# Turning three of four sets of token tiles by the DMA crossbar instead of TensorE

### Which function is being tuned?

```python
x = x + 0.5 * ffn(layernorm(x), W)       # absmax-quantised tokens times ternary weight
x = x + attn(layernorm(x), Wq..Wo)       # gated linear attention, 16 heads of 128
x = x + 0.5 * ffn(layernorm(x), W)

def ffn(x, weight):
    alpha = max(mean(abs(weight)), eps)
    w_q = clip(round(weight / alpha), -1, 1)
    beta = max(max(abs(x), axis=-1) / 127, eps)
    x_q = clip(round(x / beta), -127, 127)
    return (x_q @ w_q.T) * alpha * beta

def attn(x, Wq, Wk, Wv, Wg, Wo, gamma, beta):
    q, k, v = x @ Wq.T * K**-0.5, x @ Wk.T, x @ Wv.T
    g = log_sigmoid(x @ Wg.T)
    # per head, over the tokens: S = S * exp(g) + k v^T ;  y = q S
    return layernorm(y, gamma, beta) @ Wo.T
```

### What does the change do?

The sets A and L of slabs 1 to 7 and C of all slabs are turned by DMA transposes (`dma_start_transpose`), one for each tile of 128 x 2048, issued by SyncE behind the weight loads of certain units. A and L of slab 0 and all Y sets stay on TensorE. The 1536 of A and C is taken off by a second VectorE pass over nb, in place; xT of A and C holds half precision and is read so by the matmuls. VectorE waits, before it writes a tile of nb, for the transfer or the transposes that read it last.

```diff
+        XT = [count(f"turned{t}") for t in range(TPS)]
...
+        def nb_read(kind, g, t):
+
+            i = nb_sets.index((kind, g)) if (kind, g) in nb_sets else 0
+            if i == 0:
+                return None
+            k, gg = nb_sets[i - 1]
+            return TD.of("turn", k, gg, 7) if k == "Y" else XT[t].of(k, gg)
...
+            def cross(kind, g, t):
+
+                e.wait_ge(*VD.of("nb", kind, g, t))
+                e.dma_start_transpose(out=xTof(g)[:].rearrange("p (ic s) -> p ic s", s=SLAB)
+                                      [:, :, t * 128:(t + 1) * 128], in_=nbt(t)
+                                      ).then_inc(*XT[t].up(kind, g, by=16))
+
+            def crossings(done):
+
+                (kind, g), b = done
+                if kind == "H" and g + 1 < NSL and 10 <= b <= 13:
+                    cross("A", g + 1, b - 10)
+                if kind == "P1" and g > 0 and b == 3:
+                    cross("L", g, 0)
+                if kind == "P4" and g + 1 < NSL and b == 0:
+                    cross("L", g + 1, 1)
+                if kind == "P4" and g + 1 < NSL and b == 1:
+                    cross("L", g + 1, 2)
+                    cross("L", g + 1, 3)
+                if kind == "P4" and b == 3:
+                    for t in range(1 if g + 1 < NSL else TPS):
+                        cross("C", g, t)
+                if kind == "V" and g > 0 and b == 0:
+                    cross("C", g - 1, 1)
+                if kind == "V" and g > 0 and b == 1:
+                    cross("C", g - 1, 2)
+                    cross("C", g - 1, 3)
...
                 if done[0][0] == "P5":
                     store(done[0][1], done[1], 3)
+                else:
+                    crossings(done)
...
                         open_bank(phase, k)
+                        if k < TPS and (kind == "C" or (kind in "AL" and g > 0)):
+                            e.wait_ge(*XT[t].of(kind, g))
...
                 for t in tiles:
+                    read = nb_read(kind, g, t)
+                    if read is not None:
+                        e.wait_ge(*read)
                     e.tensor_scalar(nbt(t).bitcast(F16), xs(g, t), sf[kind][:, t:t + 1], cb[kind][:, t:t + 1],
-                                    ALU.mult, ALU.add).then_inc(*VD.up("nb", kind, g, t))
+                                    ALU.mult, ALU.add).then_inc(*VD.up("nbu", kind, g, t))
+                for t in tiles:
+                    e.wait_ge(*VD.of("nbu", kind, g, t))
+                    e.tensor_scalar(nbt(t).bitcast(F16), nbt(t).bitcast(F16), -MAGIC, None, ALU.add
+                                    ).then_inc(*VD.up("nb", kind, g, t))
...
-                    if g + 1 < NSL and h in TA:
-                        for i in TA[h]:
-                            turn("A", g + 1, i)
...
-                    fat(("P4", g), "Y", later("L", g + 1, 6))
-                    fat(("V", g + 1), "L", later("C", g, 8))
+                    fat(("P4", g), "Y")
+                    fat(("V", g + 1), "L")
...
-                if kind in "AC":
-                    e.activation(dst[:, i * 1024:(i + 1) * 1024], pT[ti % 2][:].bitcast(F16), ACTF.Identity,
-                                 bias=mmag[:]).then_inc(*SD.up("pT", ti))
+                if kind == "A":
+                    e.copy(dst[:, i * 1024:(i + 1) * 1024].bitcast(F16), pT[ti % 2][:].bitcast(F16)
+                           ).then_inc(*SD.up("pT", ti))
```

More of the change, by code:

```diff
@@ L162, in emit @@
         one1 = sb("one1", 1, F32, 4)
-        mmag = sb("mmag", 1, F32, 4)
         onesf = sb("onesf", 128, F32, 4)
@@ L253, in first_tile @@
             return g % NSLAB == 0 and t == 0
-        TA = {11: (0,), 12: (1,), 13: (2, 3), 14: (4, 5), 15: (6, 7)}
+        nb_sets = []
+        for g in range(NSL):
+            nb_sets += [("A", g + 1), ("Y", g), ("L", g + 1), ("C", g)]
+        nb_sets = [s for s in nb_sets if s[1] < NSL]
+        def nb_read(kind, g, t):
[4 more added lines that the diff above has]
+            return TD.of("turn", k, gg, 7) if k == "Y" else XT[t].of(k, gg)
         blk = ctx.enter_context(nc.Block())
@@ L272, in store @@
                             in_=ost[:, t * 512:(t + 1) * 512]).then_inc(*OD[t].up(g, b, by=16))
+            def cross(kind, g, t):
[22 more added lines that the diff above has]
+                    cross("C", g - 1, 3)
             for n in range(NU + 3):
-                done = units[n - 3] if n >= 3 else (("", 0), 0)
+                done = units[n - 3] if n >= 3 else (("none", 0), 0)
                 if done[0][0] == "P5":
@@ L340, in turn @@
                 nonlocal ti
-                half = kind in "AC"
+                half = kind == "A"
                 if i == 0:
@@ L359, in open_bank, with fat @@
                     e.wait_ge(*emptied(*before))
-            def fat(phase, kind, after):
+            def fat(phase, kind, after=None):
                 g = phase[1]
-                xt = xTof(g)
+                xt = xTof(g)[:].bitcast(F16) if kind in "AC" else xTof(g)[:]
                 for b in range(4):
@@ L372, in fat @@
                         open_bank(phase, k)
+                        if k < TPS and (kind == "C" or (kind in "AL" and g > 0)):
+                            e.wait_ge(*XT[t].of(kind, g))
                         for ic in range(NB):
-                            if k == 0 and ic % 2 == 0:
+                            if k == 0 and (kind == "Y" or (kind in "AL" and g == 0)) and ic % 2 == 0:
                                 e.wait_ge(*SD.of("xT", kind, g, ic // 2))
@@ L382, in fat @@
                             TD.note("unit", n)
-                        after(k)
+                        if after is not None:
+                            after(k)
             def post(g, h):
@@ L464, in tail @@
                     turn("Y", g, k - 8)
[L466 to L473, removed]
             e.wait_ge(*CL.of("all"))
@@ L479, in _ @@
             e.matmul(pA[:, 0:1], onesf[:], acc1[:], start=True, stop=True).then_inc(*TD.up("alpha"))
-            fat(("P1", 0), "A", nothing)
+            fat(("P1", 0), "A")
             for i in range(8):
                 turn("L", 0, i)
-            fat(("V", 0), "L", nothing)
+            fat(("V", 0), "L")
             for g in range(NSL):
@@ L492, in _ @@
                         tail(g, k)
[L493 to L496, removed]
+                    fat(("P4", g), "Y")
+                fat(("P5", g), "C")
         @blk.vector
@@ L717, in _ @@
             e.memset(one1[:], 1.0).then_inc(*VD.up())
-            e.memset(mmag[:], -MAGIC).then_inc(*VD.up())
             e.memset(onesf[:], 1.0).then_inc(*VD.up("init"))
@@ L842, in heads @@
                         rstd("A", g + 1)
-                    if g + 1 < NSL and h in TA:
-                        for i in TA[h]:
-                            turned("A", g + 1, i)
             def tail(g, k):
@@ L855, in tail, with values @@
                     turned("Y", g, k - 8)
-            def values(g, after):
+            def values(g):
                 for k in range(16):
@@ L862, in values @@
                            ).then_inc(*SD.up("ev", ("V", g), k))
-                    after(k)
-            def nothing(k):
-                pass
             e.wait_ge(*VD.of("init"))
@@ L883, in _ @@
                 turned("L", 0, i)
-            values(0, nothing)
+            values(0)
             for g in range(NSL):
@@ L890, in _ @@
                     rstd("L", g + 1)
-                    for i in range(8):
-                        turned("L", g + 1, i)
                     rstd("C", g)
[L895 to L898, removed]
+                    values(g + 1)
                 else:
                     rstd("C", g)
-                    for i in range(8):
-                        turned("C", g, i)
     return nc, {name: c.at for name, c in counts.items()}
```

### What did one profiled run look like?

How to read it: one execution, slowest core, us unless ns; L and a number is a source line. 1 busy time by engine, 2 the same in 40 slices (tenths; PEclk the granted TensorE clock), 3 DMA queues, 4 the chain that set the end, 5 groups by cost and what they waited for, 6 DMA issues and landing times.

```text
span 3608.1 us, 51919 instructions; the slowest of 8 cores (3595.5 to 3608.1 us)
## 1 busy us (share of the span) xinstructions
PE 3414.4 (95%) x19426; PEld 1691.7 (47%) x19426; DVE 1999.8 (55%) x3732; ACT 875.4 (24%) x1441; POOL 33.3 (1%) x66
## 2 busy tenths in 40 slices
PE   0788899999999999999999999999999999999988
PEld 0243444445544454445544455444554445444544
DVE  4816656177642876248661686428762486614663
ACT  4022221123221332213311232212322133212320
POOL 0000000000000000000000000000000000000000
PEclk9989999999999999999999999999999999999989
DMA  7599978563346433463335533364334634344423
GB/s 212 167 189 216 214 197 245 175 172 132 141 149 192 147 141 140 154 202 137 138 140 176 176 139 141 140 193 157 141 141 149 204 127 152 140 163 158 143 97 117
DMA packets 66115, 582.40 MB, mean 161 GB/s; under 512 B 7392, under 2 KB 7424, under 8 KB 27984
## 3 DMA queue, kind: packets, MB, share of 16 engines
q1 hardware_dynamic: 57600, 520.12, 40.5%
q0 software_dynamic: 8272, 58.97, 10.7%
HBM read 553.89 MB, written 83.89 MB: 177 GB/s over the span
## 4 chain that ended last, share of the span: by engine, by line
PE 82%; DMA 8%; DVE 6%; issue 2%; ACT 1%; SPq 1%; DVEq 0%; ACTq 0%; POOLq 0%
PE pj L376 48%; PE pj L442 28%; DMA ring<-wh 4%; PE pT L350 3%; DMA s_h<-ring 2%; DMA fw<-fw 1%; SPq L266 1%; PE pP L416 1%; DVE bnA L552 1%; PE pT L391 1%; PE pY L426 1%; PE pA L399 1%; DVE S L659 1%; PE pY L429 1%; DVE ring L580 1%
## 5 line engine op out<-in xcount | busy, mean ns | idle before, releaser
L376 PE MATMUL pj<-ring,xT 128*128 128x512 bf16 x8192 | 1815.0, 381 | 35.1 <-DVE ring L580 32.0
L442 PE MATMUL pj<-xT,ring 128*128 128x512 bf16 x6144 | 1375.6, 382 | 41.2 <-DMA ring<-wh 41.2
L376 PEld LDWEIGHTS pj<-ring,xT 128*128 128x128 bf16 x8192 | 795.1, 98 | 960.7 <-issue 52.1
L442 PEld LDWEIGHTS pj<-xT,ring 128*128 128x128 bf16 x6144 | 591.8, 98 | 730.2 <-issue 63.4
L775 DVE SCALAR_TENSOR_TENSOR ost<-pj,coC,res 128x512 f32<-128x512 f32 x128 | 96.1, 751 | 710.1 <-PE pj L376 710.1
L594 DVE TENSOR_TENSOR_SCAN Cs<-rest_s,lsg 128x512 f32<-128x512 bf16 x128 | 156.2, 1220 | 259.3 <-ACT lsg L831 259.3
L828 ACT ACTIVATE lsg<-pj 128x512 f32<-128x512 f32 x128 | 76.4, 597 | 839.8 <-PE pj L442 791.1
L588 DVE SCALAR_TENSOR_TENSOR res<-pj,coA,res 128x512 bf16<-128x512 f32 x128 | 95.9, 749 | 190.8 <-PE pj L376 190.8
L833 ACT ACTIVATE E<-Dl 128x512 bf16<-128x512 f32 x128 | 80.6, 629 | 374.6 <-DVE sm L603 371.3
L350 PE MATMUL pT<-idenh_s,nb 128*128 128x128 f16 x1024 | 80.6, 230 | 82.0 <-DVE nb L543 74.7
L588 DVE SCALAR_TENSOR_TENSOR res<-pj,res 128x512 bf16<-128x512 f32 x128 | 88.3, 690 | 122.0 <-PE pj L376 121.8
(11 more groups left out here) (108 smaller groups left out, 2331.8 us busy)
## 6 DMA issues: line engine op xcount, KB each, us to landing
ring<-s_h SPq DMA_DIRECT2D x112, 1536.0 KB, 6.6
ring<-s_f SPq DMA_DIRECT2D x60, 2048.0 KB, 8.1
ring<-s_v SPq DMA_DIRECT2D x28, 2048.0 KB, 7.8
ring<-s_o SPq DMA_DIRECT2D x28, 2048.0 KB, 7.8
out<-ost SPq DMA_DIRECT2D x128, 256.0 KB, 4.4
ring<-wh POOLq DMA_DIRECT2D x16, 1536.0 KB, 22.8
s_h<-ring SPq DMA_DIRECT2D x16, 1536.0 KB, 20.5
fw<-fw SPq DMA_DIRECT2D x16, 1024.0 KB, 36.4
```

Source lines behind the costliest of these rows:

```text
L376: mm = e.matmul(bank(phase, k)[:], xt[:, ic * SLAB + t * 128:ic * SLAB + (t + 1) * 128], ring[n % 3][:, ic * 512:(ic + 1) * 512], start=ic ...
L442: mm = e.matmul(bank(phase, 3 * h + j)[:], ring[n % 3][:, ic * 384 + j * 128:ic * 384 + (j + 1) * 128], xt[:, ic * SLAB:(ic + 1) * SLAB], ...
```

### How long did it take before?

| | |
|---|---|
| median of 3 runs | 3613.42 us (3609.04 to 3667.52) |
| profiled execution, its own time | 3609.64 us |
| its span | 3608.1 us |
| PE busy | 3414.4 us (95%) |
| DVE busy | 1999.8 us (55%) |
| ACT busy | 875.4 us (24%) |
| DMA, mean | 161 GB/s |
| chain of waits | PE 82%, DMA 8%, DVE 6%, issue 2% |
| chain, by line | PE pj L376 48%, PE pj L442 28%, PE pT L350 3% |
| granted TensorE clock, cores 0 to 7 | 0.984 to 0.988 |

### What did the forecast say?

TensorE, busy 95% of the span, was taken as the bound. 3613 - 79 (transposes) + 3 (second pass, start) + 5 (second pass, slabs) + 8 (slab 0 waiting) = 3550 us, 8 times in 10 between 3525 and 3700.

### What happened to the run time?

Run time went down by 1.2%.

The changed kernel takes 3568.39 us (median) against 3611.23 us of the kernel before: ratio 0.9882, 95% interval 0.9852 to 0.9913. It is faster by 1.2%, some 43 us.

A forecast was written before the change was run, and what follows sets the result against it.

The forecast's parts named there:

- no clear case for or against 2%: Whole kernel: faster by over 2% (below 3541 us) 0.36, within 2% 0.36, slower by over 2% 0.28.
- the main term: TensorE's stream: 176 groups of eight transposes removed at 0.45 us each, 79 us saved.
- two costs: VectorE's second pass, 3 us at the start and 5 us over the slabs; new waiting in slab 0, 8 us.
- ScalarE's 180 us less of work: ScalarE's copies go too, but that engine is 24% busy, so this buys nothing.
- the slack: SyncE's queue: loads asked for two units ahead; takes up to about 9 us per crossing, priced at about 2 us.
- The forecast's rival: Crossings hold queue or SyncE some 15 us, TensorE waits some 60 us a slab, about 4000 us; slower by over 2%: 0.28.
- The second pass: VectorE among the heads, nearly full, TensorE already waiting 1.62 us once: 5 us added over the slabs.
- The 3 us: Start of the kernel: four tiles of the second VectorE pass, where TensorE waits for them, cost about 3 us.
- 8 us of new waiting: Slab 0, where cast loads and write-backs fill the queues: 8 us allowed for crossings.
- The end: Last slab: transposes with their ScalarE copies give way to four crossings one behind another, about even.

### Why was the prediction right, and where its terms were off?

The forecast was 3550 us with 3525 to 3700 as its range, and no clear case for or against 2%; measured are 3568 us, 1.2% faster. The direction and the main term were right, two costs were put too small: 16 us were added for them in all, 33 to 36 were paid.

**The main cause.** The kernel is faster since TensorE, busy 95% of the time, no longer does 176 groups of eight transposes, each of which moved the start of the next bank of wide matmuls by 0.45 us (from 3.45 to 3.90 us). The forecast took this as 79 us. Its 3.45 is the step between the starts; 55.42 us over 16, from which it says it comes, is 3.46, and that changes nothing. In P4 and V (attention output and values) of the six middle slabs, where 96 of these groups stood, the whole of it is there: 705.9 us became 662.1. With the transposes put back beside the crossings and ScalarE's copies left out, these phases were again at 705.9 us and the kernel at 3631.62 us, slower than the 3611.4 us of the kernel before. So it is TensorE's time, and ScalarE's 180 us less of work are worth nothing that these runs show, as forecast.

**Outside slab 0 the DMA transposes fit into the slack, as forecast.** The forecast put such a crossing at about 2 us of the queue by its size and the slack at about 9 us each. One lands 9.5 us after its issue and holds SyncE, the engine that issues it, for 6.7 us in the median: three times the price, and still under the slack. In the middle slabs TensorE (core 3) still waits for no load and no turned tile, and without all crossings of the first ffn's tokens the heads phases there stay as they are (1117.1 against 1118.3 us). The forecast's rival, in which crossings outrun the two units of weights that are asked for ahead and the kernel takes 4000 us, did not come. In the Trainium skill, "Advanced Engine Details and Errata", section "X-Bar Transpose (TRN2)", such transfers are as fast as ordinary ones, with 350 to 400 GB/s expected. This case's trace does not agree: on core 3 the DMA engine time of SyncE's queue grew from 40.5% of 3608.1 us to 50.1% of 3552.3 us, that is by 318 us for 46.15 MB more, or 145 GB/s (167 GB/s on core 0), with what the weight loads lost beside them counted in; before, the same queue moved 520.12 MB in 1461 us of engine time, 356 GB/s. Even four crossings by themselves, at the end of the program, land about 2.5 us apart, 0.52 MB each, which makes 210 GB/s. The measurement decides.

**The second pass was mis-sized.** The forecast gave 5 us to the second VectorE pass over the slabs, and saw that TensorE waits for VectorE among the heads, in one wait of 1.62 us; over the middle slabs there were six, 10.0 us in all. It gave no working for the 5 us. The heads of slabs 1 to 6 should have gained 21.6 us and gained 7.9, so 13.7 were lost. With the pass left out they took 11.2 us less, TensorE's wait for VectorE's masked scores (the tile Asb) went from 20.0 us (12 times) back to 10.6 (6 times), and the kernel took 3550.61 us. So the pass costs 11.2 us there: TensorE met a late VectorE once more in each slab. The other 2.5 us are nearly all in the heads of slab 2, beside a short stretch at half clock. The 3 us that the forecast allowed for the pass at the start were not seen (256.7 us before, 255.7 after, to the first head).

**Slab 0 was mis-sized.** The forecast allowed 8 us of new waiting there. Slab 0's heads and the phases from there to the heads of slab 1 should have gained 10.8 us and lost 7.5, a cost of 18.3 us. The step that was wrong is that a crossing was priced as an entry in the queue: it also holds SyncE, up to 27.55 us behind a write-back of weights, so that the next weight loads are issued late. TensorE waited 11.5 us in place of 3.2 for the first load of P1(1), the first ffn of slab 1, and 3.7 in place of 0 for the first load of V(1), the values of slab 1, a wait that the profile puts down to VectorE (core 3; the others have 7.9 to 12.0 and 3.4 to 5.3 us). The clock was granted at half for 18.8 us in this part against 3.4 before, worth up to 7.7 us, as an estimate, since work at half clock takes twice its time. These together, up to 20 us, are of the size of the cost. With the eight crossings of slab 0 left out, the load of P1(1) was issued at 466 in place of 481 us, both waits were gone, the half clock fell to 10.2 us, and the kernel took 3552.15 us. Over the phases that was 10.8 of the 18.3 us. With those of the first ffn left out and the others kept it was 3.8 us: the wait for V(1)'s load stayed.

The last 7.5 us no run isolates. Three parts can be named: the half clock was still 6.8 us longer than before the change (up to 3.4 us); with the transposes put back, slab 0's heads grew by 1.9 of the 3.6 us, so about 1.7 us were never there to be gained; and leaving out the second pass gave 1.3 us. These are estimates, and the heads of slab 0 took 228.8 to 232.8 us over the cores already before the change.

**The end** was forecast as even and is: the gap before the last P5 went from 18.2 to 14.5 us on core 3 (after it, until the first crossing has landed), and the last P5 then runs 1.5 us longer. With the second pass left out this end was 2.7 us shorter.

The sum, by the phase medians: -79.2 + 13.7 (heads) + 18.3 (slab 0) + 2.0 (end, against the 3.6 taken out there) - 0.6 + 0.9 (P4 and V; P5) - 1.0 (start) = -45.9 us, against -45.7 us between the spans of the median cores. That 3568 us is inside the range owes something to the range's width, since both costs were over twice what was allowed.

### What carries over to other kernels?

When TensorE bounds the kernel, the distance between the starts of two banks with and without the small work between them is a good price for that work: it held in the P4 and V phases of six slabs, where TensorE waited for nothing else, and gave less in the heads, where it did (17.0 of 21.6 us). Then ask of what replaces it which in-order engine it stands on: a pass of 0.7 us a tile on VectorE, which is 146 of 185 us busy in a heads phase and which TensorE already waits for there, cost 11 us in the steady slabs, where transfers of 9.5 us on a queue with two units of slack cost nothing that was seen. And in the start-up stage, which still casts and writes back its weights, TensorE already waited 41.2 us for loads before the change, so a new transfer is best kept out of it or priced there by itself. Last, a wait that the profile puts down to different small instructions on different cores is not that engine's: here it was a weight load landing.

### What did the runs show of the hardware?

A crossing of 128 x 2048 two-byte values (a DMA transpose from nb to xT) holds the engine that issues it, where a plain load of 2 MB holds it for 0.33 us. The only plain transfers that held it over 2 us were the 16 issued one behind another at the start, up to 6.2 us. In the changed kernel, instructions that touch nb, the issues (duration ns min/median/max) and the landings:

```profile
L289 SPq DMA_TRANSPOSE xT<-nb x88: 1674/6728/24622, 445.2 to 3502.5; - x88
...
DMA to landing us min/median/max: 4.2/9.5/27.5
```

How long it holds goes with what is ahead of it in the queue: four in a row with the queue otherwise empty, at the end of the program, take 9.82 us together, about 2.5 us each. In the middle slabs of core 3 one takes 6.2 to 8.3 us right behind a weight load of 1.5 or 2 MB, 3.7 to 4.6 us when that load was issued about 4 us earlier, and 2.0 us (once 3.8) when it was issued almost 10 us earlier. Behind the write-backs of slab 0 the five on core 3 took 27.55, 6.63, 6.09, 19.75 and 7.55 us. Timeline of core 0, the end of the program:

```profile
3495.16 9.82 SPq L289 DMA_TRANSPOSE xT<-nb  x4
3499.71 25.62 PE L420 MATMUL pj<-ring,xT 128*128 128x512 bf16 x108 [14.41 <-DMA xT<-nb]
```

It also moves many small packets: 183,040 more in the queue for 88 crossings, 2,080 each, and the count of packets under 512 bytes grew by the same 183,040.
